# Layer 2's aggregation with 22 row slots and 22 one-hot slots, and its 440 TensorE steps as a loop of 22

**Trace summary.** One profiled execution on the slowest core, in us unless ns is written; L12 is line 12 of the kernel. 1 busy time (PEld: TensorE's weight loads), 2 busy tenths in 40 slices (PEclk: granted clock), 3 DMA queues, 4 the chain that ended last, 5 costly groups with the idle time before them and its releaser, 6 DMA issues.

```text
span 2954.8 us, 44341 instructions
## 1 busy us (share of the span) xinstructions
PE 2690.3 (91%) x10643; PEld 1767.6 (60%) x10643; DVE 1076.6 (36%) x2094; ACT 1094.4 (37%) x3115; POOL 1661.3 (56%) x1723
## 2 busy tenths in 40 slices
PE   8977989999989999999997899999998999998998
PEld 8744545555568888888885455555555444444444
DVE  5630401122167777777778110000001122212222
ACT  1100110011137878788876111111111444545454
POOL 1276766666335666566553565566531666666665
PEclk8988989999999999999999999999999999999999
DMA  7531232222348888888883241222222988888887
GB/s 250 163 93 33 65 83 73 62 80 61 89 127 258 265 265 262 267 262 262 262 252 108 57 133 57 63 58 62 59 68 77 304 276 278 279 297 294 295 282 234
DMA packets 160322, 503.13 MB, mean 170 GB/s; under 512 B 56787, under 2 KB 57084, under 8 KB 159871
## 3 DMA queue, kind: packets, MB, share of 16 engines
q0 software_dynamic: 97392, 354.51, 39.1%
q1 hardware_dynamic: 54449, 143.18, 15.0%
q10 hardware_dynamic: 8396, 4.34, 0.6%
HBM read 422.31 MB, written 79.53 MB: 170 GB/s over the span
## 4 chain that ended last, share of the span: by engine, by line
PE 87%; issue 8%; DVE 2%; DMA 1%; ACT 1%; DVEq 1%; ACTq 0%; POOL 0%; SPq 0%; POOLq 0%
PE banks L691 41%; PE banks L825 20%; PE banks L844 10%; PE banks L848 10%; PE banks L539 2%; PE banks L549 1%; PE banks L592 1%; DVE big L1597 1%; DMA ring<-xr_table,row_idx 1%; PE banks L721 1%; PE banks L712 1%; PE banks L532 0%; DMA big<-in_W_turned 0%; DVEq L1592 0%; ACT ring L896 0%
## 5 line engine op out<-in xcount | busy, mean ns | idle before, releaser
L691 PE MATMUL banks<-work 128*125 128x384 f32 x3600 | 1239.4, 497 | 93.2 <-issue 90.8
L1236 POOL DMA_INDIRECT ring<-xr_table,row_idx x880 | 838.0, 952 | 554.3 <-PE banks L825 189.4
L691 PEld LDWEIGHTS banks<-work 128*125 128x125 f32 x3600 | 677.3, 191 | 586.8 <-issue 163.3
L1213 POOL DMA_INDIRECT big<-k_table,row_idx x754 | 732.2, 971 | 408.0 <-issue 217.6
L825 PE MATMUL banks<-ring,work 128*125 128x193 f32 x3520 | 635.0, 335 | 63.2 <-issue 38.8
L825 PEld LDWEIGHTS banks<-ring,work 128*125 128x125 f32 x3520 | 569.8, 188 | 128.4 <-issue 88.6
L1018 ACT ACTIVATE work<-work,wE 128x125 f32<-128x125 f32 x1760 | 553.8, 388 | 146.5 <-PE banks L825 111.3
L987 ACT COPY ring<-banks 125x384 f32<-125x384 f32 x300 | 139.9, 481 | 1208.5 <-PE banks L691 559.2
L1597 DVE TENSOR_TENSOR big<-big,banks 125x772 f32 x440 | 421.7, 958 | 172.6 <-PE banks L825 144.7
L844 PE MATMUL banks<-ring,work 128*125 128x384 f32 x880 | 366.2, 498 | 49.1 <-issue 37.5
L848 PE MATMUL banks<-ring,work 128*125 128x386 f32 x880 | 368.7, 501 | 10.7 <-issue 10.5
(11 more groups left out here) (242 smaller groups left out, 1017.8 us busy)
## 6 DMA issues: line engine op xcount, KB each, us to landing
xr_table<-ring SPq DMA_DIRECT2D x75, 337.8 KB
xr_table<-ring SPq DMA_DIRECT2D x75, 336.9 KB
ring<-xr_table,row_idx POOLq DMA_INDIRECT x880
work<-in_L_gnn_W SPq DMA_DIRECT2D x36, 384.0 KB, 6.6
big<-k_table,row_idx POOLq DMA_INDIRECT x754
work<-in_x_turned SPq DMA_DIRECT2D x25, 375.0 KB, 8.2
out<-work SPq DMA_DIRECT2D x25, 336.0 KB
big<-in_x_turned SPq DMA_DIRECT2D x20, 375.0 KB, 4.1
```

Source lines behind the costliest of these rows:

```text
L691: last = pe.matmul(bank[b][0:TN, 0:n_cols], xT_slot(k, TN)[:, c, :], w_cols(r, first, n_cols)[:, c, :], start=(c == 0), stop=(c == DC - 1))
L1213: nc.gpsimd.indirect_dma_start(k_at(l, st), None, ktab[l], bass.IndirectOffsetOnAxis(ap=row_idx[:, st:st + 1], axis=0)).then_inc(s["k_gath ...
L1236: nc.gpsimd.indirect_dma_start(ring[:, st % GS, 0:ROWW[l]], None, xrtab[l], bass.IndirectOffsetOnAxis(ap=row_idx[:, st:st + 1], axis=0)).t ...
```

**Starting point.**

- median of 3 runs: 2957.66 us (2951.38 to 2960.16)
- the profiled execution: 2956.49 us, span 2954.8 us
- granted TensorE clock, mean: 0.968
- TensorE matmuls / GpSimd / ScalarE / VectorE busy, share of the span: 91% / 56% / 37% / 36%
- layer 2's matmuls of the aggregation (two lines), share of the chain that ended last: 10% and 10%
- HBM read, written: 422.31 MB, 79.53 MB

**Task.**

```python
xr = jnp.einsum('nd,rdf->rnf', x, W)
oi = xr[etype, dst]
oj = xr[etype, src]
alpha = jax.nn.leaky_relu(oi @ q + oj @ k, NEG_SLOPE)
m = jax.ops.segment_max(alpha, dst, num_segments=n_nodes)
e = jnp.exp(alpha - m[dst])
z = jax.ops.segment_sum(e, dst, num_segments=n_nodes)
a = e / (z[dst] + EPS)
msg = (a[:, :, None] * oj.reshape(-1, heads, out_ch)).reshape(-1, heads * out_ch)
out = jax.ops.segment_sum(msg, dst, num_segments=n_nodes) + b
...
h = jax.nn.elu(rgat_conv(x, W1, q1, k1, b1, src, dst, edge_type, HEADS1, OUT1, n))
out = rgat_conv(h, W2, q2, k2, b2, src, dst, edge_type, HEADS2, OUT2, n)
...
x = _layernorm(x + out, axis=-1)
```

**Modification.** Layer 2's aggregation gets 22 row slots, eight in `ring` and 14 in `big` where that is free by then, and 22 one-hot slots; the distances get 11 slots in `big`. TensorE's 440 written-out steps become a loop of 20 turns with 22 steps each, in which the values that a step waits for and the address of its tile number come from registers. GpSimd also waits for `w_ready`, as the new slots lie where the attention was computed. No residual tile is loaded during the dense products any more: all 25 go through the five slots of `work`, the first five after eight steps.

```diff
@@ -53,6 +53,9 @@
     AHEAD = 4
     GS = 8
     KG = 11
+    ROWS_AHEAD = [GS, 22]
+    GAPS = 11
+    assert STEPS % ROWS_AHEAD[1] == 0 and ROWS_AHEAD[1] % GAPS == 0
     assert STEPS % GS == 0 and STEPS % (2 * KG) == 0
     U = 5
     SPLIT = TN // 16 * 16
@@ -212,25 +215,26 @@
         MASKS_AT = o
         last_only, first_only = key, big[0:ROWS, o + RL:o + 2 * RL]
         assert o + 2 * RL <= ACCW
-        gaps = rel[:, 0:AHEAD * TN].rearrange("p (s n) -> p s n", s=AHEAD)
-
-
-        one_hots = [work[:, sum(WORK) - AHEAD * h * TN:].rearrange("p (s h n) -> p s h n", s=AHEAD, h=h) for h in HEADS]
+        MORE_ROWS = ROWS_AHEAD[1] - GS
+        gaps = big[:, MORE_ROWS * RW:MORE_ROWS * RW + GAPS * TN].rearrange("p (s n) -> p s n", s=GAPS)
+        assert MORE_ROWS * RW + GAPS * TN <= ALPHA_AT
+
+        HOT_SLOTS = [AHEAD, ROWS_AHEAD[1]]
+        one_hots = [work[:, sum(WORK) - n * h * TN:].rearrange("p (s h n) -> p s h n", s=n, h=h) for n, h in zip(HOT_SLOTS, HEADS)]
         hot = work[:, sum(WORK) - AHEAD * (HM + 1) * TN:sum(WORK) - AHEAD * HM * TN].rearrange("p (s n) -> p s n", s=AHEAD)
-        assert AHEAD * (HM + 1) * TN <= WORK[2]
+        assert AHEAD * (HM + 1) * TN <= WORK[2] and HOT_SLOTS[1] * TN <= WORK[2]
+
+        def row_slot(l, j):
+
+            if j < GS:
+                return ring[:, j, 0:ROWW[l]]
+            return big[:, (j - GS) * RW:(j - GS) * RW + ROWW[l]]
         SLOTS = 4
         slots = banks.rearrange("p (s b) x -> p s (b x)", s=SLOTS)
 
-        spare = [(max(RL * R * HM + RL * R, looking_room(1)[-1]), ALPHA_AT), (ALPHA_AT + RL, AMAX_AT),
-                 (AMAX_AT + RL, K_AT), (K_AT + STEPS, K_AT + STEPS * HM)]
-        early = [big[0:TN, at:at + D] for a, b in spare for at in range(a, b - D + 1, D)]
-        EARLY = len(early)
-
         def residual(t):
 
-            if t < EARLY:
-                return early[t]
-            return work[0:TN, (t - EARLY) % U * D:((t - EARLY) % U + 1) * D]
+            return work[0:TN, t % U * D:(t % U + 1) * D]
 
         def finished(t):
 
@@ -238,7 +242,7 @@
 
         summed = work[0:TN, 2 * U * D:(2 * U + 1) * D]
         tile_of = big[0:1, K_AT:K_AT + STEPS // 2].bitcast(I16)
-        assert (2 * U + 1) * D <= WORK[0] and EARLY + U < NT
+        assert (2 * U + 1) * D <= WORK[0]
 
         def slot_sum(t):
 
@@ -337,7 +341,7 @@
                    "q_used places_loaded places_hot looked k_taken k_found").split()}
         for n, k in (("x_loaded", U), ("drow_loaded", 2), ("staged_stored", SG)):
             shared[n] = [sem(f"{n}{i}") for i in range(k)]
-        x_early, turn_gate = sem("x_early"), sem("turn_gate")
+        turn_gate = sem("turn_gate")
         w2_ready, places_set, places_stored = (sem(n) for n in ("w2_ready", "places_set", "places_stored"))
         w1_loaded = [sem(f"w1_loaded{r}") for r in range(R)]
         turned_w1_loaded = [sem(f"turned_w1_loaded{i}") for i in range(WSLOTS)]
@@ -355,6 +359,14 @@
                          ("row_gathered", GS), ("h_stored", 0 if l == 0 else U), ("xT_stored", 0 if l == 0 else U)):
                 s[n] = [sem(f"{n}{i}_{l}") for i in range(k)]
             LS.append({**shared, **s})
+
+        row_gathered_more = sem("row_gathered_more")
+        free_by_then = ([(n, 16 * STEPS // GS) for n in LS[0]["row_gathered"]]
+                        + [(LS[l]["k_gathered"][g], 16 * k_landed(l, RC - 1, g)) for l in range(2) for g in range(2)]
+                        + [(row_gathered_more, 0), (ev_gathered, 16 * RC)])
+        row_landed = [[(n, 0) for n in LS[l]["row_gathered"]] for l in range(2)]
+        row_landed[1] += free_by_then[:MORE_ROWS]
+        assert all(len(row_landed[l]) == ROWS_AHEAD[l] for l in range(2))
 
         def heads(ap, h):
             return ap.rearrange("p (h w) -> p h w", h=h)
@@ -473,9 +485,6 @@
                     store_dense(k, k % 2, NT - U + k)
                     if k < 2:
                         load_dense(k, k, k)
-                    for t in range(k, EARLY, U) if l == 1 else ():
-                        for a, b in PARTS:
-                            sp.dma_start(residual(t)[a:b, :], x[t * TN + a:t * TN + b, :]).then_inc(x_early, 16)
                 with sp.Fori(0, R) as i:
                     for k in range(DC):
                         tile = DC * i + k
@@ -501,16 +510,16 @@
                     def load_residual(t):
                         for a, b in PARTS:
                             sp.dma_start(residual(t)[a:b, :], x[t * TN + a:t * TN + b, :]
-                                         ).then_inc(s["x_loaded"][(t - EARLY) % U], 16)
-
-                    sp.wait_ge(s["step_done"], 2 * GS)
-                    for t in range(EARLY, EARLY + U):
+                                         ).then_inc(s["x_loaded"][t % U], 16)
+
+                    sp.wait_ge(s["step_done"], ROWS_AHEAD[1] + GS)
+                    for t in range(U):
                         load_residual(t)
                     for t in range(NT):
                         sp.wait_ge(s["h_out"], t + 1)
                         for a, b in PARTS:
                             sp.dma_start(out[t * TN + a:t * TN + b, :], finished(t)[a:b, :]).then_inc(s["h_stored"][t % U], 16)
-                        if EARLY <= t < NT - U:
+                        if t < NT - U:
                             load_residual(t + U)
                     for k in range(U):
                         sp.wait_ge(s["h_stored"][k], 32 * (NT // U))
@@ -800,7 +809,7 @@
                 else:
                     meets.append(lambda: turn_e(0))
                     spots = [(17, 4), (17, 5), (18, 0), (18, 1), (18, 2), (18, 3), (19, 2)]
-                pe.sem_inc(s["step_done"], GS)
+                pe.sem_inc(s["step_done"], ROWS_AHEAD[l])
                 for i in range(PAIRS - 2, PAIRS):
                     dense_pair(i, dict(zip(spots, meets)))
                 if H > 1:
@@ -833,21 +842,25 @@
 
                     def tile_count(st):
 
-                        return pe.value_load(tile_of[0:1, st:st + 1], min_val=1, max_val=NT)
-
-                    tiles = tile_count(0)
-                    for st in range(STEPS):
-                        at = (tiles % SLOTS) * (512 * 8 // SLOTS)
-                        pe.wait_ge(s["row_gathered"][st % GS], 16 * (st // GS + 1))
-                        pe.wait_ge(s["hot_built"], st + 1 + AHEAD)
-                        pe.wait_ge(s["slot_free"], tiles)
-                        pe.matmul(sums[0:TN, bass.ds(at, HALF)], one_hots[l][:, st % AHEAD, 0, :],
-                                  ring[:, st % GS, 0:HALF], start=False, stop=False, skip_group_check=True)
-                        if st + 1 < STEPS:
-                            tiles = tile_count(st + 1)
-                        pe.matmul(sums[0:TN, bass.ds(at + 512, ROWW[l] - HALF)], one_hots[l][:, st % AHEAD, 0, :],
-                                  ring[:, st % GS, HALF:ROWW[l]], start=False, stop=False, skip_group_check=True
-                                  ).then_inc(s["step_done"], 1)
+                        return pe.value_load(tile_of[0:1, bass.ds(st, 1)], min_val=1, max_val=NT)
+
+                    with pe.Fori(0, STEPS // ROWS_AHEAD[1]) as i:
+                        tiles = tile_count(ROWS_AHEAD[1] * i)
+                        for j in range(ROWS_AHEAD[1]):
+                            st = ROWS_AHEAD[1] * i + j
+                            at = (tiles % SLOTS) * (512 * 8 // SLOTS)
+                            landed, landed_by_then = row_landed[1][j]
+                            row = row_slot(1, j)
+                            pe.wait_ge(landed, landed_by_then + 16 * (i + 1))
+                            pe.wait_ge(s["hot_built"], st + 1 + GAPS)
+                            pe.wait_ge(s["slot_free"], tiles)
+                            pe.matmul(sums[0:TN, bass.ds(at, HALF)], one_hots[l][:, j, 0, :],
+                                      row[:, 0:HALF], start=False, stop=False, skip_group_check=True)
+                            if j + 1 < ROWS_AHEAD[1]:
+                                tiles = tile_count(st + 1)
+                            pe.matmul(sums[0:TN, bass.ds(at + 512, ROWW[l] - HALF)], one_hots[l][:, j, 0, :],
+                                      row[:, HALF:ROWW[l]], start=False, stop=False, skip_group_check=True
+                                      ).then_inc(s["step_done"], 1)
 
 
         @block.scalar
@@ -1021,22 +1034,22 @@
 
                 if l == 1:
                     act.wait_ge(s["w_ready"], HM + 1 + l)
-                    act.sem_inc(s["hot_built"], AHEAD)
+                    act.sem_inc(s["hot_built"], GAPS)
 
                     def distance(st, slot):
                         nc.scalar.activation(gaps[:, slot, :], iota_n[:, :], ACT.Abs, scale=-1.0,
                                              bias=dloc[:, bass.ds(st, 1)]).then_inc(s["gap_set"], 1)
 
                     distance(0, 0)
-                    for i, last_turn in turns(act, STEPS, GS):
```

(25 more changed lines are left out.)

**Predicted.** The prediction took layer 2's aggregation to be bound by a ring of waits, not one engine. Steps falling from 1.49 to near 1.40 us, 440 x 0.09, would save 40 us, giving 2916 us, range 2885 to 2962 us.

**After the run.** Change in run time: +1.8%.

The change made the kernel slower: 3010.87 us median of 8 runs (3007.44 to 3017.3) against 2958.26 us of 8 (2951.38 to 2962.74), ratio 1.0182, 95% interval 1.0168 to 1.0195. The profiled execution took 3008.56 us, span 3006.8 us.

The account below looks back on a forecast made before the run.

Parts of the forecast that it names:

- TensorE and ScalarE stall because the slots are few, and with 22 these gaps mostly go: Layer 2's aggregation: with 22 slots of each kind, waits for single steps stop, so gaps in the 1.49 us steps mostly go.
- 59 us at best: Layer 2's aggregation: most that could be saved, from 656 us to about 597 us, with the DMA left as limit.
- What is left is the DMA, 1.33 to 1.36 us a step: Layer 2's aggregation: DMA, 0.89 busy, limits steps to 1.33 us, or about 1.36 us with nine more residual tiles.
- The start stays as it is: Start of layer 2's aggregation: claimed unchanged, as was the tail, so the 40 us saving came from the steps alone.
- The loop's arithmetic keeps a step near 1.40 us: TensorE's loop: register arithmetic for two waits and one address leaves steps near 1.40 us, saving 40 us over 440 steps.
- strongest way to the other side: TensorE's loop: register arithmetic over 0.35 us a step, sequencer 1.53 us or more, about 2975 us; chance of slower 0.14.

**Why the prediction was wrong.**

**The main cause.** The change took 52.6 us more for two reasons, and both were undone one by one. TensorE's loop costs 43 us of it: with its steps written out again and all else of the change kept, the kernel took 2965.5 us instead of 3010.87 (as ratios to the kernel before, 1.0038 and 1.0182). The long first series of gathers, with 22 row slots to fill, costs most of the rest: with the loop kept and GpSimd held to eight steps ahead, the first 22 steps fell from 60.0 to 41.2 us (37.6 before) and the time to 2988.43 us. With both undone the kernel took 2954.66 us, the time of before (1.0006, 0.9991 to 1.0020). The two feed on each other: the loop put alone into the kernel before cost 29 us (1.0097, 1.0070 to 1.0123), and the 22 row slots filled ahead, with written-out steps, 11 us (2965.5 against 2954.66). Behind the first 22 steps the loop's price, 35 us, lies in long stalls and not in a slower even pace: steps over 2.2 us lost 79.8 us over the array's 1.29 us a step in the changed kernel and 44.0 us with its steps written out, steps between 1.31 and 1.45 us only 4.2 and 1.0 us. Why a loop brings more such steps (58 against 30) is open.

**"TensorE and ScalarE stall because the slots are few, and with 22 these gaps mostly go": this step failed.** The stalls were read rightly from the rows (ScalarE 3.40 us behind `step_done`, TensorE 0.60 us behind the one-hot), but not what made them. The trace before shows it in the same stall:

```profile
2601.29 0.81 PE L848 MATMUL banks<-ring,work 128*125 128x386 f32 x2
...
2605.26 0.95 POOL L1236 DMA_INDIRECT ring<-xr_table,row_idx  x1 [1.47 <-PE banks L848]
```

The step that freed ScalarE's one-hot slot is the one whose second matmul started at 2,601.29 us and ended, by the profile, at 2,602.10. ScalarE's wait for it ended at 2,605.22 us, and GpSimd's wait for the same step at 2,605.26, both 3.1 us later; two more steps had ended by then. The slots were free, the signal was late. Nor is this stall an exception: of ScalarE's 105 waits of over 1 us for TensorE behind the first 22 steps, 100 ended over 1 us after the end of the step that freed the slot, with a median of 3.2 us over the 105. With 22 one-hot slots, written-out steps and GpSimd held to eight steps ahead, steps took 1.488 us against 1.492. With 22 row slots used as well, written out, they took 1.474 us behind the first 22, 7 us less in all, where the prediction saw 59 us at best. The gaps mostly moved. Count as late what lies over 0.65 us, half a step in full flow, between the starts of two matmuls: between steps, where the waits lie, this fell from 65.1 to 34.4 us, and within steps, where a register read lies and no wait, it rose from 25.8 to 67.1 us, 17.5 us of it in the first 22 steps.

**"What is left is the DMA, 1.33 to 1.36 us a step": failed.** Gathers of half rows in the kernel before brought the share of time in which the DMA engines were busy from 0.89 to 0.58, and the step from 1.492 to 1.496 us. A share of 0.89 was no limit here.

**"The start stays as it is": failed, by 22.4 us over the first 22 steps.** ScalarE and TensorE went to an instruction every 2 to 6 us while GpSimd issued 27 gathers one after the other, and the granted clock fell to 0.50 behind TensorE's stalls. What is late there is not the rows: ScalarE waited for semaphores of its own, TensorE for a register read.

**"The loop's arithmetic keeps a step near 1.40 us": the pace was right, the step was not.** Where TensorE had nothing else to wait for, its sequencer, exposed, went from 1.18 us a step to between 1.34 and 1.38 us, near the estimate of 1.40. But the stalls that were to vanish grew instead, and the steps took 1.559 us. The prediction's strongest way to the other side, a sequencer at 1.53 us a step and about 2975 us, came near the measured step by luck: the sequencer never was that slow, and the 22 us of the start are missing in it.

**What the stalls are.** They go with GpSimd's issuing. A gather takes GpSimd 955 ns and 0.30 us follow, so at 1.25 us a gather it issues almost without rest beside steps of 1.29 us. Halving the bytes or the rows of a gather hardly changed this density (64 rows take 907 ns), and left both kernels' times as they were. In the changed kernel the inputs were there: behind the first 22 steps each step's gather instruction had ended at least 27 us and its one-hot at least 22 us before it began. Halving the number of gathers, in the changed kernel with its loop and slots, brought it from 3010.87 to 2908.84 us, the first 22 steps from 60.0 to 39.1 us, the others from 1.559 to 1.380 us, and the lateness within steps from 83.2 to 24.5 us. Half the gathers also means half the rows and bytes, but the changed kernel with 64 rows in each of its 440 gathers moved the same amount (86.76 against 86.75 MB in this stage) and took 3012.75 us, so the number of gathers decides. That dense gathers make other engines' semaphores and register reads late is shown by this pair and by the traces, where ScalarE slows some 5 to 9 us into a series of gathers and recovers a few microseconds after its end. The lateness is not confined to these two: with written-out steps and 22 row slots, 25 first matmuls of a step got their second instruction late, by up to 1.15 us and 19 us in all, and the kernel has nothing between the two. By what path inside the chip is open, and so is whether GpSimd's issuing itself does it or what each gather sets off, its landing signals for instance, as half the gathers halved both. The loop's own price without lateness was not taken apart either: with half the gathers 37.5 us stay over 1.29 us a step, 12.5 of them in 200 steps between 1.31 and 1.45 us.

The Trainium skill, page "DMA: Bandwidth & Descriptors", section "SWDGE vs HWDGE vs iDMA", says that for a DMA issued from GpSimd a program on that engine computes the descriptors and writes them into rings in SBUF. The trace agrees that the issue occupies GpSimd, 955 ns for 128 rows; that it takes 907 ns for 64 shows that little of it goes by the row.

The jumps themselves cost little. From the last step of a turn to the first of the next, 18 turns lost 11.4 us over 1.29 us each, where the same steps lost 1.6 us before; eleven of them lost 0.25 us or less, the other seven are stalls of 0.46 to 2.65 us. The instruction queue in the DMA view of the stage, before (packets, MB, share):

```profile
q8 instruction: 24, 0.39, 0.2%
```

and after:

```profile
q8 instruction: 2, 0.03, 0.0%
```

24 fetches became two (the other written-out kernels had 24 in this stage, those with a loop two or three): the body of 22 steps is not fetched again at each turn. The Trainium skill, page "Runtime: NRT & Kernel Launch", section "Instruction fetch mechanics", warns that a taken branch out of the fetched window waits for a fetch and that unrolling is preferred where possible. The advice held here, but not for that reason, as these two packets show.

**What to carry to other kernels.**

Ask of a wait what made the other side late before adding slots: if the awaited step had ended 3.1 us before the wait did, as here, the signal is late and more slots mostly move the wait. When an engine issues gathers almost without a pause, a deeper queue removes the pauses in which the others recover; here a limit of eight ahead was worth 10 us or more. And before writing steps as a loop, read from a stalled step how long the sequencer takes by itself: at 1.18 of 1.29 us a step there was little room for values that come from registers, and the stalls that the loop made longer cost more than this pace.

**What was not expected of the hardware.**

A read of one number from SBUF into TensorE's register, in a step with no other wait, kept the weights of the second matmul waiting for up to 6.50 us (those at 2,312.81 us) while GpSimd issued gathers. ScalarE, with nobody to wait for, was as slow as one instruction in 3 us. Neither went away when the gathers moved half the bytes (first 22 steps 59.2 us) or half the rows (59.8 us). And in the kernel before, TensorE's signal that a step was done released ScalarE and GpSimd together, 3.1 us after the step's end.
